# Loading the rotation table, the triangle and the last weights behind the fourth gather, on a language-model tower over 8 cores

## The chip, the cores and the metric
## The reference, cut to what matters
```python
def reference(x, t0, t1, t2, w0, w1, w2, wq, bq, ..., W_r, W_k, W_v, mu_r, mu_k):
    # x: [32, 512] token ids; three tables of width 256, 64, 16, by range of the id
    out = 0
    for i in range(3):                       # cutoffs 0, 5000, 15000, 25000
        mask = (x >= lo) & (x < hi)
        out = out + where(mask, tables[i][clip(x - lo)] @ weights[i], 0)   # to width 256
    h = out
    h = h + attn(layernorm(h))   # 16 heads of width 16, rotation by position, causal softmax
    h = h + ffn(layernorm(h))    # token shift, sigmoid(r) * (relu(k)^2 @ W_v)
    return h                     # [32, 512, 256]
```

## The kernel before, in words
Each core computes 4 sequences (b = 0 to 3) of 512 tokens, in 4 blocks (tb) of 128 tokens. The host joins the three tables into one of 25,002 rows of 336 floats (256 + 64 + 16), so that a token's row holds its entry and zeros beside it. A **gather** (`gather{tb}.{b}`, line 989, an indirect DMA issued by POOL) fetches the 128 rows of one block into `emb`; its completion counts on `gathered[tb]`. TensorE transposes a block in three parts against the identity `cst[:, 0, :]` (`E{tb}.{b}`, line 478), ScalarE copies it to `embT` (line 639), and two blocks are multiplied by `wtok` (`h0`, `h1`, 12 matmuls, line 489) and copied to `h` by ScalarE (line 647). The layer norm of half u is `s1u` on VectorE (lines 815 and 818), `p1u` on POOL (lines 999 to 1004) and `n1u` on ScalarE (line 731). `x0`, `x1` transpose the result (line 499), ScalarE and VectorE split it into a high and a low part (lines 654 and 889), `v0`, `v1` make the values (line 524), and `R0`, `I0`, `R1`, `I1` make q and k (line 511) from the split weights `wqkv_hi`, `wqkv_lo`, which ScalarE and VectorE make from `stage` (lines 735 and 870). VectorE rotates by the table `rope` (line 902, 758, 759). SP then copies the parts of q and k into the stacks `qs` and `ks` (`sh`, `sl`, line 340), and the first matmul of the scores, `M0.0` (line 426), waits for these copies. From there the steady state runs: maxima (M, with the causal mask `cst[:, 1:, :]`, line 834), exponentials (U, line 620), the product with the values (V, line 457), and the dense parts of each sequence between them.

**The order of the work is written out by hand**: `ORDER` has one list for each engine (SP, PE, ScalarE `act`, VectorE `dve`, POOL), and each engine takes its items strictly in turn; semaphores join them. The beginnings of the lists matter here. PE: `warm.0` (20 matmuls on zeros), `E0 E1 h0 E3 E2 h1`, then `E1` of the second sequence, `x0`, `E0` of the second sequence, `v0`, `x1`, `R0`, `I0`. VectorE, after some memsets: `vset idx kset wqkv s10 cast s11 x0 x1 R0 I0`. Its item `cast` (lines 849 to 862) waits for the constants' load, clears `mbf` and fills it with bf16 copies of parts of the identity and of the triangle `cst[:, TB, :]`. POOL: four gathers, `qset` (a memset of `qs`, 3.53 us), then gathers 0 and 1 of the second sequence (each waits for the transposes of its block), `p10`, gather 2, `p11`, gather 3.

**The loads** are all issued by SP, on one hardware queue (q1 in the profile): the ids, `cst` (320 KB: identity, 3 blocks of zeros, triangle), `wtok` in two parts (256 and 128 KB, the last with 48 rows of zeros), then `loadqkv` (line 303): q, k and v's weights (768 KB), their biases `bqk` (2 KB) and `rope` (512 KB). `loadrest` waits for the fourth gather (`gathered[TB - 1]`, line 309) and then issues the four other weight matrices of 256 KB each and three small arrays. The gathers are on q0, the software queue. Both queues are served by the same 16 DMA engines.

Of the kernel before, what the change touches and what calls it, by code (L numbers as in the profile page):

```python
# [16 lines left out]
P = 128  # L17
# [11 lines left out]
EW = E0 + E1 + E2  # L29
EC = (EW + P - 1) // P  # L30
ROWS = 25000
R64 = P // 2
# [36 lines left out]
    ),  # L69
# [78 lines left out]
def count_results():  # L148

    slot, place, turn = {}, {}, {}  # L150
    seen = dict.fromkeys(SLOTS, 0)
    for u in ORDER["pe"]:
        if len(u) == 3:
            unit = u[:2]
            slot[unit], place[unit], turn[unit] = u[2], len(place) + 1, seen[u[2]]
            seen[u[2]] += 1
    return slot, place, turn
# [5 lines left out]
def place(step, key):  # L163
    return PLACE.get((step, key), 0)

def tower(nc, ids, table, w_tok, w_qkv, b_qk, w_p, b_v, b_p, w_r, w_k, w_v, mu, cos_sin, consts, out):
    with ExitStack() as ctx:
# [67 lines left out]

        ids_in, tok_in, cst_in, qkv_in, rope_in, rest_in = (sem(f"{x}_in") for x in ("ids", "tok", "cst", "qkv", "rope", "rest"))
        gathered = [sem(f"gathered{j}") for j in range(TB)]
# [56 lines left out]
        def bank(step, key, e=0):  # L295

            return ps[SLOT[step, key]][:, e, :]

        def sync_part(sp, item, key):  # L300
            b = G = key
            g = G % NG
            if item == "loadqkv":
                sp.dma_start(stage, w_qkv.rearrange("(k p) c -> p k c", p=P)).then_inc(qkv_in, 16)
                sp.dma_start(bqk[:], b_qk).then_inc(qkv_in, 16)
                sp.dma_start(rope[:], cos_sin).then_inc(rope_in, 16)
            elif item == "loadrest":

# [11 lines left out]
            elif item[:2] in ("sh", "sl"):  # L320

                c, part = int(item[2]), int(item[1] == "l")
                if b == 0:
                    sp.wait_ge(stack_set, 2)
                if part == 0:
                    sp.wait_ge(qk_hi_done, KC * b + c + 1)
                else:
                    sp.wait_ge(qk_lo_done, KC * b + c + 1)

                if b > 0:  # L330
                    last = NG * (b - 1) + 2 * c + 1
                    sp.wait_ge(filled, max(place(f"M{k}", last) for k in range(NM)))
                    sp.wait_ge(filled, max(place(f"U{k}", last) for k in range(NE)))
                src = (qk_hi, qk_lo)[part]
                for k in range(3):
                    for s, (stack, of) in enumerate(((qs, Q_PART[k]), (ks, K_PART[k]))):
                        if of != part:
                            continue
                        for j in range(2):
                            sp.dma_start(stack[2 * k + j:P:8, HG * c:HG * c + HG, :].bitcast(F32),  # L340
                                         src[R64 * s:R64 * s + R64, c, j, :].bitcast(F32)).then_inc((hi_in, lo_in)[part][c], 16)
            elif item in ("mh", "ml"):

                j = int(item == "ml")
                if j == 0:
                    sp.wait_ge(max_hi_done, G + 1)
                else:
                    sp.wait_ge(*read_out("T", G))
                if G == 0:
                    sp.wait_ge(stack_set, 2)  # L350
                sp.dma_start(qs[KQK + j:P:R64, 2 * g:2 * g + 2, :].bitcast(F32), maxT[:, g % 2, j, :].bitcast(F32)
                             ).then_inc(max_in[g], 16)
            elif item in ("out0", "out1"):
                u = int(item[3])
                sp.wait_ge(fin_done[own(b)][u], turn(b) + 1)
                sp.dma_start(out[b][:, 2 * u:2 * u + 2, :], gate[own(b)][:, 2 * u:2 * u + 2, :]).then_inc(stored, 16)
            elif item == "yo":

                c = g // 2
                sp.wait_ge(y_out, G + 1)  # L360
                if G >= NG:

                    sp.wait_ge(hi_done[0]["y"], KC * (G // NG - 1) + c + 1)
                    sp.wait_ge(y_lo_done[c], G // NG)
                sp.dma_start(sums[:, g, :], y_raw[D:P:32, :]).then_inc(y_in[g], 16)
                for hd in range(HG):
                    row = 64 * (g % 2) + D * hd
                    sp.dma_start(y[row:row + D, c, :], y_raw[32 * hd:32 * hd + D, :]).then_inc(y_in[g], 16)
            elif item == "ro":
                sp.wait_ge(sums_done, G + 1)  # L370
                if G >= NG:
                    sp.wait_ge(inv_in[g], 16 * (G // NG))
                sp.dma_start(inv_dram[g].rearrange("h (q t) -> (h q) t", t=HG * T // P), inv_sums[:, g, :]).then_inc(inv_out[g], 16)
            elif item == "rb":
                c = g // 2
                sp.wait_ge(inv_out[g], 16 * (G // NG + 1))
                if G >= NG:
                    sp.wait_ge(y_norm, KC * (G // NG - 1) + c + 1)
                sp.dma_start(inv_rows[64 * (g % 2):64 * (g % 2) + 64, c, :],
                             inv_dram[g].unsqueeze(1).to_broadcast([HG, D, T])).then_inc(inv_in[g], 16)  # L380

        @block.sync
        def _(sp):
            sp.dma_start(ids_sb[:], ids).then_inc(ids_in, 16)
            sp.dma_start(cst[:], consts).then_inc(cst_in, 16)
            sp.dma_start(wtok[:, 0:EC - 1, :], w_tok[0:(EC - 1) * P, :].rearrange("(k p) c -> p k c", p=P)).then_inc(tok_in, 16)
            sp.dma_start(wtok[:, EC - 1, :], w_tok[(EC - 1) * P:EC * P, :]).then_inc(tok_in, 16)
            for item, key in ORDER["sp"]:
# [8 lines left out]

        def tensor_part(pe, item, key, *_):
            b = G = key
            g = G % NG  # L400
            if item[0] == "M":
# [3 lines left out]
                if k == 0:  # L405
                    if G == 0:
                        pe.wait_ge(cast_done, 1)
                    pe.wait_ge(hi_in[g // 2], 16 * 8 * (G // NG + 1))
# [61 lines left out]
            elif item[0] == "E":  # L470
                tb = int(item[1])
                slot_free(pe, item, key)
                if b == 0:
                    pe.wait_ge(cst_in, 16)
                    pe.wait_ge(emb_set, 1)
# [4 lines left out]
            elif item in ("h0", "h1"):  # L480
# [4 lines left out]
                for j in range(2):  # L485
                    tb = 2 * u + j
                    pe.wait_ge(*read_out(f"E{tb}", b))
                    for c in range(EC):
                        mm = pe.matmul(bank(item, key)[:, C * j:C * j + C], embT[:, tb, c, :], wtok[:, c, :],  # L489
                                       start=(c == 0), stop=(c == EC - 1))  # L490
# [78 lines left out]
            elif item in ("k0", "k1"):  # L569
# [5 lines left out]
                for c in range(KC):  # L575
                    for m, (w, x, k) in enumerate(products):
                        mm = pe.matmul(bank(item, key)[:, TH * c:TH * c + TH], w[:, k, P * c:P * c + P], x[:, k, TH * u:TH * u + TH],
                                       start=(m == 0), stop=(m == len(products) - 1))
                mm.then_inc(filled, 1)
            elif item == "warm":  # L580

# [15 lines left out]
        def _(pe):  # L597
            pe.wait_ge(warm_set, 1)
            for unit in ORDER["pe"]:
                tensor_part(pe, *unit)  # L600

        def scalar_part(act, item, key):
# [117 lines left out]
            elif item[0] == "n":  # L721

                j, u = int(item[1]) - 1, int(item[2])
                x, to = (h, xn) if j == 0 else (h1[own(b)], gate[own(b)])
                act.wait_ge(ln_shift[j], TB * b + 2 * u + 2)
                if b > 0 and j == 0:
                    act.wait_ge(filled, place(f"x{u}", b - 1))
                elif turn(b) > 0:
                    act.wait_ge(stored, 32 * b)
                for tb in (2 * u, 2 * u + 1):  # L730
                    act.activation(to[:, tb, :], x[:, tb, :], ACT.Identity, bias=ln[j]["shift"][:, tb:tb + 1],
                                   scale=ln[j]["rstd"][:, tb:tb + 1]).then_inc(ln_out[j][u], 1)
            elif item == "wqkv":
# [86 lines left out]
        def vector_part(dve, item, key):  # L820
# [28 lines left out]
            elif item == "cast":  # L849

                dve.wait_ge(cst_in, 16)
                dve.memset(mbf[:], 0.0).then_inc(cast_done, 1)
# [23 lines left out]
            elif item == "bias":  # L876
                dve.wait_ge(filled, place(item, key))
                dve.tensor_copy(bias_p[:], bank(item, key)[:, 0:C]).then_inc(emptied[SLOT[item, key]], 1)
                dve.tensor_scalar(mu_less[:], muc[:], -1.0, None, ALU.add).then_inc(mu_set, 1)
            elif item[0] == "s" and item[1] in "12":  # L880
                layer_norm(dve, int(item[1]) - 1, h if item[1] == "1" else h1[own(b)], b, int(item[2]))
# [196 lines left out]
```

## Time and profile before

| | us |
|---|---|
| median of 3 runs | 296.56 (295.84 to 298.77) |
| the profiled execution's own time | 296.25 |
| its span (slowest core, core 0) | 294.5 |
| spans of the 8 cores | 290.5 to 294.5 |
| busy on core 0: PE, VectorE, ScalarE, POOL | 255.5, 211.2, 173.5, 167.4 |

The span is from the first to the last instruction of a core; the profiled execution's time has 1.75 us around it. Everything below is in us from the span's start unless it says otherwise. In a row of a timeline the first number is the start, the second the length, and the bracket at the end tells how long the engine was idle before and what ended that. "SPq" is an instruction by which SP issues a DMA.

### The profile page before, as it was taken

How to read it: one execution, taken by the hardware profiler on the slowest of the kernel's cores; microseconds unless marked ns; L12 is line 12 of the kernel's file. 1: busy time of each engine (PE TensorE's matmuls, PEld its weight loads, DVE VectorE, ACT ScalarE, POOL GpSimd, SP SyncE). 2: the span in 40 equal slices, each digit the busy share in tenths (PEclk: the TensorE clock that was granted, in tenths of full speed). 3: DMA queues.
4: the chain of work that ended last, by engine and by line, in shares of the span. 5: the costliest groups of instructions: out<-in, count | busy, mean ns of one | idle time of the engine just before them, and what ended most of it. 6: DMA issues, size and time to landing. Idle time of an engine off the chain costs nothing.

```text
span 294.5 us, 5957 instructions; the slowest of 8 cores (290.5 to 294.5 us)
## 1 busy us (share of the span) xinstructions
PE 255.5 (87%) x2018; PEld 170.6 (58%) x2018; DVE 211.2 (72%) x531; ACT 173.5 (59%) x276; POOL 167.4 (57%) x211
## 2 busy tenths in 40 slices
PE   7077799898988989998899999998799998888884
PEld 3055578565444445466665686663547655557873
DVE  6026376899977866887788879977776977366774
ACT  1035356437385486466689765758736687875671
POOL 4624456955638627353787488276754884657310
PEclk9759999999999978999999999999669999999799
DMA  6987569731019325222411341251242121000013
GB/s 125 196 84 179 44 73 216 122 102 52 4 39 186 85 56 182 60 55 68 152 28 40 126 125 60 73 179 46 60 138 75 31 87 40 2 2 0 2 36 107
DMA packets 19571, 24.58 MB, mean 83 GB/s; under 512 B 6837, under 2 KB 10806, under 8 KB 19542
## 3 DMA queue, kind: packets, MB, share of 16 engines
q1 hardware_dynamic: 18774, 21.46, 25.9%
q0 software_dynamic: 768, 2.75, 9.5%
q8 instruction: 16, 0.26, 0.4%
q14 instruction: 13, 0.11, 0.1%
HBM read 7.42 MB, written 2.20 MB: 33 GB/s over the span
## 4 chain that ended last, share of the span: by engine, by line
PE 44%; DVE 14%; DMA 14%; ACT 9%; issue 6%; POOL 6%; SPq 5%; ACTq 0%; DVEq 0%; POOLq 0%
PE ps_pv L457 6%; SPq L340 5%; PE ps_L L566 4%; DMA emb<-in_table,row_id 4%; DMA qs<-qk_lo 4%; PE ps_L L511 4%; ACT probs L620 3%; DVE rot L902 3%; DMA inv_rows<-inv_dram 3%; DVE ps_B L834 2%; PE ps_A L489 2%; DMA inv_dram<-inv_sums 2%; PE ps_C L443 2%; PE ps_B L426 2%; POOL ln_rstd L1001 2%
## 5 line engine op out<-in xcount | busy, mean ns | idle before, releaser
L981 POOL TENSOR_SCALAR_AFFINE_SELECT probs<-probs 128x512 f32<-128x512 f32 x64 | 40.5, 647 | 44.6 <-ACT probs L620 44.5
L457 PE MATMUL ps_pv<-probs,vx 128*17 128x128 f32 (+3 forms) x512 | 46.0, 456 | 1.2 <-POOL probs L981 0.7
L620 ACT ACTIVATE probs<-ps_C 128x1024 f32<-128x1024 f32 (+2 forms) x35 | 29.3, 837 | 8.0 <-PE ps_C L443 7.8
L620 ACT ACTIVATE probs<-ps_B 128x1024 f32<-128x1024 f32 (+2 forms) x32 | 28.6, 893 | 8.3 <-PE ps_B L443 8.3
L620 ACT ACTIVATE probs<-ps_A 128x1024 f32<-128x1024 f32 (+2 forms) x29 | 26.4, 911 | 10.0 <-PE ps_A L443 9.9
L834 DVE CUSTOM_DVE_ANT_0 ps_A<-ps_A,cst 128x512 f32<-128x512 f32 (+1 forms) x46 | 28.1, 653 | 4.5 <-PE ps_A L426 4.5
L834 DVE CUSTOM_DVE_ANT_0 ps_C<-ps_C,cst 128x512 f32<-128x512 f32 (+1 forms) x44 | 26.9, 653 | 4.5 <-PE ps_C L426 4.4
L834 DVE CUSTOM_DVE_ANT_0 ps_B<-ps_B,cst 128x384 f32<-128x384 f32 (+1 forms) x38 | 22.9, 644 | 6.0 <-PE ps_B L426 5.9
L989 POOL DMA_INDIRECT emb<-in_table,row_id x16 | 16.0, 1001 | 17.1 <-PE ps_L L478 4.9
L457 PEld LDWEIGHTS ps_pv<-probs,vx 128*17 128x17 f32 x512 | 10.1, 96 | 17.3 <-issue 7.9
L805 POOL TENSOR_TENSOR mix_lo<-mix_k,mix_hi 128x512 fp32r<-128x512 f32 x9 | 11.6, 1290 | 11.9 <-ACT mix_hi L692 5.9
L443 PE MATMUL ps_C<-qs,ks 64*128 64x128 f32 (+3 forms) x90 | 15.9, 387 | 2.4 <-ACT probs L620 2.1
L834 DVE DVE_READ_ACCUMULATOR2_ANT rowmax<- 128x1 f32 x128 | 17.8, 139 | 0.0
L902 DVE SCALAR_TENSOR_TENSOR rot<-ps_L,bqk,rope 128x512 f32<-128x512 f32 x22 | 15.5, 744 | 3.2 <-PE ps_L L511 2.6
L765 POOL TENSOR_TENSOR qk_lo<-rot,qk_hi 128x1024 fp32r<-128x1024 f32 x6 | 14.2, 2372 | 4.5 <-ACT qk_hi L669 4.5
L627 ACT ACTIVATE y_raw<-ps_pv 128x512 f32<-128x512 f32 x16 | 9.5, 596 | 11.7 <-PE ps_pv L457 11.7
L426 PE MATMUL ps_B<-ks,qs 62*128 62x128 f32 (+3 forms) x94 | 15.0, 364 | 0.5 <-DMA qs<-qk_lo 0.5
L426 PE MATMUL ps_A<-ks,qs 62*128 62x512 f32 (+3 forms) x86 | 14.6, 372 | 0.9 <-DMA qs<-qk_lo 0.6
L443 PE MATMUL ps_A<-qs,ks 64*128 64x256 f32 (+3 forms) x82 | 13.1, 364 | 1.9 <-DVE rowmax L834 0.8
L443 PE MATMUL ps_B<-qs,ks 64*128 64x256 f32 (+3 forms) x84 | 14.0, 368 | 0.5 <-DVE rowmax L834 0.5
L426 PE MATMUL ps_C<-ks,qs 62*128 62x256 f32 (+3 forms) x76 | 13.9, 398 | 0.5 <-DVE rowmax L834 0.5
L443 PEld LDWEIGHTS ps_C<-qs,ks 64*128 64x128 f32 x90 | 8.5, 203 | 9.4 <-issue 4.2
(361 smaller groups left out, 693.0 us busy)
## 6 DMA issues: line engine op xcount, KB each, us to landing
qs<-qk_hi SPq DMA_DIRECT2D x32, 128.0 KB, 2.6
ks<-qk_hi SPq DMA_DIRECT2D x32, 128.0 KB, 2.6
ks<-qk_lo SPq DMA_DIRECT2D x16, 128.0 KB, 2.6
qs<-qk_lo SPq DMA_DIRECT2D x16, 128.0 KB, 2.6
y<-y_raw SPq DMA_DIRECT2D x48, 32.0 KB
inv_rows<-inv_dram SPq DMA_DIRECT2D x12, 128.0 KB
out_h<-gate SPq DMA_DIRECT2D x6, 256.0 KB, 2.2
probs<-in_w_qkv SPq DMA_DIRECT2D x1, 768.0 KB, 6.7
```

Of the source, the lines that this page charges most:

```text
L340: sp.dma_start(stack[2 * k + j:P:8, HG * c:HG * c + HG, :].bitcast(F32), src[R64 * s:R64 * s + R64, c, j, :].bitcast(F32)).then_inc((hi_in ...
L426: mm = pe.matmul(tiles[e][:, j, :], qs[R64 * e:R64 * e + KQK, hp, P * tb:P * tb + P], ks[R64 * e:R64 * e + KQK, hp, 0:width], start=not se ...
L443: mm = pe.matmul(bank(item, key, e)[:, width * j:width * j + width], ks[rows, hp, P * sbk:P * sbk + P], qs[rows, hp, P * sbk:T], start=(j ...
L457: mm = pe.matmul(ps_pv[32 * hd:32 * hd + D + 1, P * sbk:T], vx[par][:, sbk, HG * g + hd, :], probs[sbk][:, hd % 2, hd // 2, :], start=(sbk ...
L511: mm = pe.matmul(bank(item, key), w[:, k, col:col + P], x[:, k, :], start=(m == 0), stop=(m == len(products) - 1))
L566: mm = pe.matmul(bank(item, key)[:, C * j:C * j + C], x[:, k, P * tb:P * tb + P], w[:, k, :], start=(m == 0), stop=(m == len(products) - 1))
L620: act.activation(to, src, ACT.Exp, scale=SCALE).then_inc(emptied[SLOT[item, key]], 1)
L765: engine.tensor_tensor(qk_lo[:, c], rot[0][:], qk_hi[:, c].bitcast(F32), ALU.subtract).then_inc(qk_lo_done, 1)
L834: dve.tensor_tensor_reduce(out=src, in0=src, in1=mask[:, T - width:T], scale=1.0, scalar=LOWEST, op0=ALU.add, op1=ALU.max, accum_out=rowma ...
L902: dve.scalar_tensor_tensor(out=rot[m][:, j, :], in0=bank(item, key), scalar=bqk[:, 2 * c + j:2 * c + j + 1], in1=rope[:, m, :], op0=ALU.ad ...
L981: pool.affine_select(out=diag, in_=diag, compare_op=ALU.is_ge, fill=0.0, base=0, pattern=[[0, HG], [1, P]], channel_multiplier=-1).then_in ...
L989: pool.indirect_dma_start(out=emb[:, tb, 0:EW], out_offset=None, in_=table, in_offset=bass.IndirectOffsetOnAxis(ap=row_id[:, TB * b + tb:T ...
```

## The change
The triangle and the rotation's table leave the first loads. SP gets a new item `loadrope` between `loadqkv` and `loadrest`: it waits for the fourth gather, then loads `rope` (512 KB) and the triangle (64 KB, on a semaphore of its own, `tri_in`); `loadrest` follows. The identity (64 KB) is loaded where `cst` was, on `eye_in`. The three blocks of zeros of the mask are no longer loaded: VectorE clears them in `cast`, which now waits for the triangle too. The last part of `wtok` is loaded as 80 rows and not 128, and the matmuls against it use 80 rows. `M0.0` waits for the whole of `cast`. The diff also moves two pieces of code into functions and adds items that no list uses.
```diff
 ORDER = {
     "sp": (
-        "loadqkv.0 loadrest.0 sh0.0 sl0.0 neg.0 ...
+        "loadqkv.0 loadrope.0 loadrest.0 sh0.0 sl0.0 neg.0 ...
...
                 sp.dma_start(bqk[:], b_qk).then_inc(qkv_in, 16)
+            elif item == "loadrope":
+                sp.wait_ge(gathered[TB - 1], 16)
                 sp.dma_start(rope[:], cos_sin).then_inc(rope_in, 16)
+                sp.dma_start(cst[:, TB, :], consts[:, 1, :]).then_inc(tri_in, 16)
             elif item == "loadrest":
...
-            sp.dma_start(cst[:], consts).then_inc(cst_in, 16)
+            sp.dma_start(cst[:, 0, :], consts[:, 0, :]).then_inc(eye_in, 16)
...
-            sp.dma_start(wtok[:, EC - 1, :], w_tok[(EC - 1) * P:EC * P, :]).then_inc(tok_in, 16)
+            sp.dma_start(wtok[0:EL, EC - 1, :], w_tok[(EC - 1) * P:EW, :]).then_inc(tok_in, 16)
...
-                        pe.wait_ge(cast_done, 1)
+                        pe.wait_ge(cast_done, 2)
...
-                        mm = pe.matmul(bank(item, key)[:, C * j:C * j + C], embT[:, tb, c, :], wtok[:, c, :],
+                        n = P if c < EC - 1 else EL
+                        mm = pe.matmul(bank(item, key)[:, C * j:C * j + C], embT[0:n, tb, c, :], wtok[0:n, c, :],
...
             elif item == "cast":
-                dve.wait_ge(cst_in, 16)
+                dve.wait_ge(eye_in, 16)
+                dve.wait_ge(tri_in, 16)
+                dve.memset(cst[:, 1:TB, :], 0.0)
                 dve.memset(mbf[:], 0.0).then_inc(cast_done, 1)
```

## Rows read from the trace of the kernel before

**Rows 1.** The page's 40 slices: granted TensorE clock in tenths
```profile
PEclk9759999999999978999999999999669999999799
```

**Rows 2.** Spans and mean granted clock of the cores
```profile
core 0: 294.5 us, clock 0.947
core 1: 294.4 us, clock 0.954
...
core 3: 290.5 us, clock 0.958
```

**Rows 3.** Chain of waits, core 0, first 54 us: start, length, what
```profile
5.06 11.86 DMA emb<-in_table,row_id
...
17.92 4.13 PE ps_A L489 x12
...
33.34 1.64 PE ps_B L511 x6
...
53.83 0.50 PE ps_A L426 x2
```

**Rows 4.** DMA queues, 8.2 to 21 us
```profile
q0 software_dynamic: 233, 0.86, 66.1%
q1 hardware_dynamic: 387, 0.86, 30.1%
```

**Rows 5.** SP's DMA issues, start us and us, core 0
```profile
3.69 1.29 SPq L306 DMA_DIRECT2D rope<-in_cos_sin  x1
21.08 0.38 SPq L311 DMA_DIRECT2D probs<-in_w_p  x1
```

**Rows 6.** DMA issues up to 35 us: KB each, us to landing
```profile
probs<-in_w_qkv SPq DMA_DIRECT2D x1, 768.0 KB, 6.7
rope<-in_cos_sin SPq DMA_DIRECT2D x1, 512.0 KB, 16.3
...
bqk<-in_b_qk SPq DMA_DIRECT2D x1, 2.0 KB, 10.7
```

**Rows 7.** Gathers issued from 30 to 34 us: landing
```profile
DMA to landing us min/median/max: 6.2/6.7/6.7
```

**Rows 8.** DMA queues, 0 to 8.2 us: packets, MB, share of 16 engines
```profile
q1 hardware_dynamic: 877, 1.18, 65.8%
```

**Rows 9.** DMA queues, 8.2 to 17 us
```profile
q1 hardware_dynamic: 374, 0.83, 42.6%
```

**Rows 10.** POOL's timeline: the fourth gather
```profile
7.56 0.94 POOL L989 DMA_INDIRECT emb<-in_table,row_id  x1 [0.30 <-issue]
```

**Rows 11.** VectorE's timeline, core 0
```profile
23.75 0.27 DVE L852 MEMSET mbf<- 128x256 uint32 x1
...
25.67 0.23 DVE L862 CAST mbf<-cst 64x64 bf16<-64x64 f32 x1
27.15 0.75 DVE L815 BATCH_NORM_STATS2 ln_stats<-h 128x6 f32<-128x256 f32 x2 [1.25 <-ACT h L647]
```

**Rows 12.** VectorE's memset of ks, core 0
```profile
4.04 3.47 DVE L867 MEMSET ks<- 128x4096 f32 x1 [0.80 <-issue]
```

**Rows 13.** DMA queues, 21 to 23.5 us
```profile
q0 software_dynamic: 36, 0.15, 81.1%
q1 hardware_dynamic: 22, 0.02, 3.9%
```

**Rows 14.** DMA in all, 24 to 28.5 us
```profile
DMA packets 1357, 1.14 MB, mean 253 GB/s; under 512 B 364, under 2 KB 1330, under 8 KB 1357
```

**Rows 15.** SP's timeline, core 3: first load of the rest
```profile
20.40 0.38 SPq L311 DMA_DIRECT2D probs<-in_w_p  x1
```

**Rows 16.** VectorE's timeline, core 3: second statistics
```profile
25.72 0.75 DVE L815 BATCH_NORM_STATS2 ln_stats<-h 128x6 f32<-128x256 f32 x2 [1.25 <-ACT h L647]
```

**Rows 17.** Line 511 alone, 31 to 37 us, core 3 (PE, PEld, PEclk, DMA)
```profile
31.00:37.00 6.00, 3.00 (x12) 2.17 (x12) 1.00 0.48 70
```

**Rows 18.** Line 511 alone, 31 to 37 us, core 7
```profile
31.00:37.00 6.00, 4.58 (x12) 3.37 (x12) 0.72 0.62 80
```

More of the change, by code:

```diff
@@ L30 @@
 EC = (EW + P - 1) // P
+EL = EW - (EC - 1) * P
 ROWS = 25000
@@ L152, in count_results @@
     for u in ORDER["pe"]:
-        if len(u) == 3:
+        if len(u) == 3 and u[2] in SLOTS:
             unit = u[:2]
@@ L234, in tower @@
         minus_half = sb("minus_half", [P, TB])
-        ids_in, tok_in, cst_in, qkv_in, rope_in, rest_in = (sem(f"{x}_in") for x in ("ids", "tok", "cst", "qkv", "rope", "rest"))
+        ids_in, tok_in, eye_in, tri_in, qkv_in, rope_in, rest_in = (
+            sem(f"{x}_in") for x in ("ids", "tok", "eye", "tri", "qkv", "rope", "rest"))
         gathered = [sem(f"gathered{j}") for j in range(TB)]
@@ L297, in bank, with stack_copies @@
             return ps[SLOT[step, key]][:, e, :]
+        def stack_copies(engine, c, part, b, halves):
+            if b == 0:
+                engine.wait_ge(stack_set, 2)
+            engine.wait_ge((qk_hi_done, qk_lo_done)[part], KC * b + c + 1)
+            if b > 0:
+                last = NG * (b - 1) + 2 * c + 1
+                engine.wait_ge(filled, max(place(f"M{k}", last) for k in range(NM)))
+                engine.wait_ge(filled, max(place(f"U{k}", last) for k in range(NE)))
+            src = (qk_hi, qk_lo)[part]
+            for k in range(3):
+                for s, (stack, of) in enumerate(((qs, Q_PART[k]), (ks, K_PART[k]))):
+                    if of != part:
+                        continue
+                    for j in halves:
+                        engine.dma_start(stack[2 * k + j:P:8, HG * c:HG * c + HG, :].bitcast(F32),
+                                         src[R64 * s:R64 * s + R64, c, j, :].bitcast(F32)).then_inc((hi_in, lo_in)[part][c], 16)
         def sync_part(sp, item, key):
@@ L320, in sync_part @@
             elif item[:2] in ("sh", "sl"):
[L322 to L341, printed above, removed]
+                stack_copies(sp, int(item[2]), int(item[1] == "l"), b, (0, 1))
             elif item in ("mh", "ml"):
@@ L396, in slot_free, with tensor_part @@
                 pe.wait_ge(emptied[SLOT[unit]], v)
-        def tensor_part(pe, item, key, *_):
+        def tensor_part(pe, item, key, how=""):
             b = G = key
@@ L473, in tensor_part @@
                 if b == 0:
-                    pe.wait_ge(cst_in, 16)
+                    pe.wait_ge(eye_in, 16)
                     pe.wait_ge(emb_set, 1)
@@ L579, in tensor_part @@
                 mm.then_inc(filled, 1)
+            elif item[:4] == "fill":
+                if key > 0:
+                    pe.wait_ge(y_out, key)
+                for _ in range(int(how)):
+                    pe.matmul(ps_pv[:].rearrange("p (k t) -> p k t", t=P), warm[:], warm[:].unsqueeze(1).to_broadcast([P, TB, P]),
+                              start=True, stop=True, skip_group_check=True)
             elif item == "warm":
@@ L600, in _, with normalise @@
                 tensor_part(pe, *unit)
+        def normalise(engine, item, b):
+            j, u = int(item[1]) - 1, int(item[2])
+            x, to = (h, xn) if j == 0 else (h1[own(b)], gate[own(b)])
+            engine.wait_ge(ln_shift[j], TB * b + 2 * u + 2)
+            if b > 0 and j == 0:
+                engine.wait_ge(filled, place(f"x{u}", b - 1))
+            elif turn(b) > 0:
+                engine.wait_ge(stored, 32 * b)
+            for tb in (2 * u, 2 * u + 1):
+                shift, rstd = (ln[j][name][:, tb:tb + 1] for name in ("shift", "rstd"))
+                if engine is nc.scalar:
+                    step = engine.activation(to[:, tb, :], x[:, tb, :], ACT.Identity, bias=shift, scale=rstd)
+                else:
+                    step = engine.tensor_scalar(to[:, tb, :], x[:, tb, :], rstd, shift, ALU.mult, ALU.add)
+                step.then_inc(ln_out[j][u], 1)
         def scalar_part(act, item, key):
@@ L721, in scalar_part @@
             elif item[0] == "n":
[L723 to L732, printed above, removed]
+                normalise(act, item, key)
             elif item == "wqkv":
@@ L879, in vector_part @@
                 dve.tensor_scalar(mu_less[:], muc[:], -1.0, None, ALU.add).then_inc(mu_set, 1)
+            elif item[0] == "n" and item[1] in "12":
+                normalise(dve, item, b)
             elif item[0] == "s" and item[1] in "12":
@@ L1042 @@
     table[r2:r2 + len(t2), E0 + E1:EW] = t2
-    w_tok = np.concatenate([arr("L0_tok_w0"), arr("L0_tok_w1"), arr("L0_tok_w2"), np.zeros((EC * P - EW, C), f)], axis=0)
+    w_tok = np.concatenate([arr("L0_tok_w0"), arr("L0_tok_w1"), arr("L0_tok_w2")], axis=0)
     c_, j_, e_, d_, h_ = np.meshgrid(range(KC), range(2), range(2), range(8), range(4), indexing="ij")
@@ L1062 @@
     cos_sin = np.stack([np.cos(ang).astype(f).T[d_of], np.sin(ang).astype(f).T[d_of]], axis=1).astype(f)
-    consts = np.stack([np.eye(P, dtype=f)] + [np.zeros((P, P), f)] * (TB - 1) + [np.triu(np.full((P, P), MASKED, f), 1)], axis=1)
+    consts = np.stack([np.eye(P, dtype=f), np.triu(np.full((P, P), MASKED, f), 1)], axis=1)
     arrays = dict(ids=ids[0], table=table, w_tok=w_tok, w_qkv=w_qkv, b_qk=b_qk, w_p=arr("L0_attn_wp").T, b_v=b_v,
```

10 rows, old and new, of the table ORDER are left out of this document.

## The prediction
> **What bounds the kernel now.** I read the page first. TensorE is the busiest engine of the steady state, and its clock is low early on: the third of 40 slices has 5 tenths [rows 1]. That points at the start, which is all that this change touches. The spans of the cores come next: core 0 is slowest, core 1 is 0.1 us behind it, core 3 is 4 us faster [rows 2]; what one core gains is no use if core 1 gains less. Then the chain of waits of the first 54 us [rows 3]. The reader is to see that it runs from the second gather (issued 5.06, landed 16.92) through h0 (12 matmuls, 4.13 us at the low clock), the layer norms and R0 (33.34) to the first matmul of the scores, M0.0, at 53.83. No engine bounds this stretch: it is a chain of latencies, and its first link is 11.86 us of a gather. Last come SP's issues and the DMA queues in windows, and VectorE's timeline, because the change puts a new wait into VectorE's list.
>
> Why does that gather take 11.86 us? In the window 8.2 to 21 the 16 engines are full: q0, the gathers, has 66.1% and q1, the loads, 30.1% [rows 4]. What q1 still moves there is the biases and the rotation's table, which lands 16.3 us after its issue at 3.69 [rows 5, 6]. Three gathers issued at 30 to 34 us, with no loads beside them, take 6.2 to 6.7 [rows 7].
>
> **The gathers (gain).** The loads that stay ahead are 8 KB of ids, 64 identity, 256 + 80 `wtok`, 768 weights and 2 biases: 1,178 KB, or 1.21 MB. Before, q1 had moved 1.18 MB by 8.2 us [rows 8], so with the change it is empty at about 8.3, and the gathers have the engines to themselves. What q1 took after that goes: up to 17 us that is 42.6% of 8.8 us, 3.75 us [rows 9]; up to 21 it is 30.1% of 12.8, 3.85 us [rows 4]. The second gather then lands at 16.92 - 3.75 = 13.2 and the fourth, which releases SP at 21.08 [rows 5], at 17.2. From below: if the gathers' own packets are slow for another reason and only half of this comes back, the fourth lands at 19.1. From above: a gather needs 6.7 us, so the fourth, issued at 7.56 [rows 7, 10], lands no sooner than 14.3.
>
> If nothing else stood in the way, everything up to M0.0 would follow by 3.75 to 3.85 us, because each step from the second gather to M0.0 starts when the one before ends.
>
> **The triangle (loss).** `cast` stands in VectorE's list between `s10` and `s11`, and it now waits for the triangle. Before it started at 23.75, right behind `s10`, and ended at 25.90; `s11` started at 27.15, so it was hidden with 1.25 us to spare [rows 11]. Now the triangle is issued behind the table. SP issues the table at 17.2 for 1.3 us [rows 5] and the triangle at 18.5. When does it land? After SP's issue at 21.08 before the change, q1 moved only 0.02 MB up to 23.5, beside 81.1% of gathers of the second sequence [rows 13]; those gathers stand behind the fourth in the same way after the change. So some 2.4 us pass before q1 gets going. Then 512 + 64 KB, 0.59 MB, at the 253 GB/s of the weights that followed [rows 14] is 2.3 us, and I add 0.7 us for the gathers that are still in flight and for the completion. That is 5.4 us behind the fourth gather, at 22.6. From below 4.1 us (1.3 + 2.3 and half a microsecond, if the table starts at once); from above the 10.7 us that the biases took from issue to landing [rows 6], which is rival four. I take 5.4, from the nearest rows [rows 13, 14].
>
> `cast` itself gets longer by one memset of 384 columns: at 3.47 us for 4,096 columns [rows 12] that is 0.33 us, so 2.5 us in place of 2.15. It ends at 5.4 + 2.5 = 7.9 us behind the fourth gather, and `s11` can't start sooner. On core 0 `s11` started 6.07 us behind it (27.15 - 21.08), so it moves from 27.15 to 25.1: gain 2.05. But on core 3 it started 5.32 behind (25.72 - 20.40) [rows 15, 16], and so it is on six of the eight cores, core 1 among them (5.18 to 5.32); there the gain is 3.85 - (7.9 - 5.3) = 1.25 us. Behind `s11` in VectorE's list are `x0` (the low part, for which `v0` waits on TensorE) and so `x1` and R0: the whole chain waits with it.
>
> **What costs nothing.** The table is first used by the rotation behind R0's 1.64 us, near 33 after the change; it lands some 10 us sooner. The mask and `mbf` are first used at M0.0, 28 us behind `cast`, so its longer wait (`cast_done` 2) and the memset cost nothing there. `loadrest` comes 1.7 us later behind the fourth gather on SP and 2.3 us later in the queue, but the gather is 3.85 sooner; its weights are used only behind R0, and SP's next items, the copies of q and k, wait for R0 too. The identity is 64 KB in place of 320: sooner. The matmuls with 80 rows run over the same columns, so I take no change; at most the rows saved count in full, a third of 12 matmuls by 3/8, 0.5 us of 4.13, a gain. The second sequence's gathers wait for transposes that come 3.8 us sooner, and keep their place behind the fourth.
>
> **The sum.** Core 0: 294.5 - 2.05 = 292.45; core 1: 294.4 - 1.25 = 293.15 and so the slowest [rows 2]. The steady state behind M0.0 is the same work in the same order, so I let the shift pass through it whole. The span falls by 1.35, the profiled execution's 296.25 to 294.9, the median of 296.56 to **295.2 us**.
>
> **Rivals.**
> *1. The gathers come at their own pace.* For: q1 is empty at 8.3, and a later gather takes 6.7 us [rows 7]. Against: q0 alone held 66.1% of 12.8 us [rows 4], 8.5 us, for 0.86 MB, five gathers' worth, so 1.7 us for each, and four of them that begin at 8.3 are not through before 15.1 plus the completion. Then the fourth lands at 14.3, 2.9 sooner than in my sum; the triangle moves with it: 295.2 - 2.9 = 292.3.
> *2. The clock falls while TensorE waits for `s11`.* With the triangle's wait TensorE stands idle some 2.6 us more before `v0`. On core 7 the clock fell at that place already: the 12 matmuls of R0 and I0 took 4.58 us at 0.72 against 3.00 us at 1.00 on core 3 [rows 17, 18], 1.58 more. Then 295.2 + 1.6 = 296.8. Against: core 3 has the same waits there and kept its clock. The Trainium skill ("TensorE: Matmul & The Clock Gate", Part 1: The HAM clock gate) says that the clock is halved after an idle stretch; the rows of core 7 agree, and by that rule a longer wait makes it likelier.
> *3. Only half of q1's time comes back.* The fourth gather lands at 19.1 and the gain of 1.95 is less than the loss of 2.6: 0.65 us slower, 297.2. For: behind the fourth gather q0's packets stayed slow with q1 nearly silent, 0.15 MB in 81.1% of 2.5 us [rows 13]. Against: q1 did hold 30.1% of full engines.
> *4. The triangle starves (slower).* The 2 KB of biases, issued right behind the 768 KB that landed in 6.7 us, took 10.7 [rows 6]: small packets in q1 had to pass beside the gathers. If the triangle, behind the table, does the same, it lands at 18.5 + 10.7 = 29.2, 12.0 behind the fourth gather; `s11` then starts 14.5 behind it in place of 5.3, and 9.2 - 3.85 is a loss of 5.35: 301.9. The point from which it decides: a triangle that lands over 6.65 us behind the fourth gather (5.3 + 3.85 - 2.5) makes cores like core 1 slower than before. Against: only two gathers are in flight then, not four. The Trainium skill ("DMA: Bandwidth & Descriptors", Queues, rings and completion order) has each DMA engine take turns between the queues packet by packet; the two shares agree [rows 4], and by that rule the triangle, last in its ring, pays for every packet of the gathers that is left.
>
> **How the numbers follow.** My forecast 0.45 (295.2, between 294.2 and 296.0), rival one 0.17 (292.3), two 0.17 (296.8), three 0.12 (297.2), four 0.09 (301.9). The range leaves out four and the far end of one: 292.2 to 298.0. About 1%, 3 us, is what a measurement can tell from no change. Faster by more (below 293.6) is rival one and the lower tail of my own case, 0.23; slower by more (above 299.5) is rival four and a little of three, 0.11; the rest, 0.66, lies between.
>
> **What the profile after would show.** Right: q1 silent from 8.3 us until the fourth gather; TensorE's second transposes at 13.3 in place of 17.05; SP's table at 17.2; VectorE idle ahead of `cast` until a landing of `cst`, and `s11` right behind `cast`, not released by ScalarE's `h`; R0 1 to 2 us sooner, M0.0 by the same. Wrong: a second gather that lands after 15; `cast` that starts without a wait for DMA; a granted clock of 0.5 at R0; the shift at M0.0 not found again at the end.

## The result, and the profile after

The change made the kernel slower: 300.86 us as the median of 14 runs (298.54 to 308.51) against 296.62 us of 14 runs of the kernel before, ratio 1.0122 with a 95% interval of 1.0093 to 1.0150. The program has a second, slower state in some of its executions, and all ratios and intervals here are of the executions outside it; so the ratio makes the loss 3.6 us where the medians of all runs make it 4.2. I had forecast 295.2. The profiled execution took 302.19 us; its slowest core is now core 2:

```profile
core 0: 293.5 us, clock 0.953
...
core 2: 300.5 us, clock 0.938
core 3: 293.6 us, clock 0.946
```

Seven of the eight cores got slower and core 0, the slowest before [rows 2], 1.0 us faster; so everything below is compared as the mean of the eight cores, or on core 3. First the gathers. On core 0 the two queues from 8.2 us to the landing of the fourth gather (19.9) now stand so, where [rows 4] had 66.1% and 30.1%:

```profile
DMA packets 337, 0.93 MB, mean 80 GB/s; under 512 B 157, under 2 KB 157, under 8 KB 337
q0 software_dynamic: 242, 0.89, 94.2%
q1 hardware_dynamic: 95, 0.05, 1.5%
```

The loads are out of the way, as forecast, but on this core the gathers gained little from it: 0.89 MB in 94.2% of 11.7 us, where 0.86 MB had needed 66.1% of 12.8. Worked out from these shares, a packet of the gathers took 0.58 us before and 0.73 after. Core 0 is the extreme: in the kernel before it had the largest share of q1 and the shortest packets. On core 1 of that kernel q1 held less from 8.2 us to the landing of its fourth gather (20.64):

```profile
q1 hardware_dynamic: 387, 0.84, 23.7%
```

On the other six cores it was 17.9 to 21.2%. In the mean of the eight cores, the gathers' own engine time from 8.2 us to the landing of the fourth was 10.1 us before and 10.1 after, with packets of 0.66 and 0.74 us, and q1's was 2.9 us before. Next SP and VectorE on core 3, where [rows 15] had 20.40 for the landing of the fourth gather and [rows 16] 25.72 for `s11`:

```profile
18.99 0.33 SPq L328 DMA_DIRECT2D rope<-in_cos_sin  x1
19.37 0.71 SPq L329 DMA_DIRECT2D cst<-in_consts  x1
```
```profile
20.22 0.75 DVE L834 BATCH_NORM_STATS2 ln_stats<-h 128x6 f32<-128x256 f32 x2 [2.10 <-ACT h L676]
...
26.20 0.38 DVE L872 MEMSET cst<- 128x384 f32 x1 [4.95 <-DMA cst<-in_consts]
...
28.50 0.19 DVE L883 CAST mbf<-cst 64x64 bf16<-64x64 f32 x1
28.72 0.75 DVE L834 BATCH_NORM_STATS2 ln_stats<-h 128x6 f32<-128x256 f32 x2
```

The reader is to see the bracket of the second line, 4.95 us idle until the triangle landed, and that the last line has no bracket: `s11` is released by nothing but the end of `cast`. `cast` could start 7.2 us behind the fourth gather. Last, TensorE's clock from 27 to 36 us (columns: PE, PEld, VectorE, ScalarE, POOL busy, granted clock, DMA share, GB/s), core 3 of the kernel before and then of the changed one:

```profile
27.00:36.00 9.00, 6.84 (x39) 5.64 (x40) 3.46 (x6) 2.56 (x5) 4.81 (x8) 1.00 0.47 75
```
```profile
27.00:36.00 9.00, 4.43 (x21) 3.77 (x21) 3.81 (x15) 2.56 (x5) 4.45 (x7) 0.64 0.38 67
```

Before, two cores had a clock clearly below 1.0 in this window; now all eight do, with a mean of 0.64. The starts of the steps that matter, means of the eight cores in us, from the timelines of the profiled kernels (the clock is that of 27 to 36 us, the end is the span):

| kernel | ratio | 4th gather | `s11` | R0 | clock | M0.0 | end |
|---|---|---|---|---|---|---|---|
| before | 1 | 21.5 | 27.0 | 33.2 | 0.95 | 54.2 | 292.6 |
| changed | 1.0122 | 18.8 | 28.3 | 35.3 | 0.64 | 56.6 | 296.2 |
| cast_behind_x0 | 0.9962 | 18.4 | 24.1 | 30.5 | 0.94 | 52.5 | 291.1 |
| tri_early | 0.9993 | 19.1 | 24.9 | 31.1 | 0.98 | 54.1 | 293.6 |
| tri_early_128 | 0.9968 | 19.5 | 25.2 | 31.4 | 0.98 | 54.0 | 292.3 |
| tri_ahead_of_rope | 1.0019 | 18.9 | 26.4 | 32.9 | 0.71 | 54.9 | 293.2 |
| fill_clock | 1.0143 | 18.2 | 27.9 | 34.0 | 0.97 | 56.5 | 294.1 |
| zeros_only | 1.0084 | 21.0 | 27.0 | 33.2 | 0.93 | 55.1 | 294.3 |
| rope_late_only | 0.9946 | 18.9 | 24.4 | 30.9 | 0.93 | 52.3 | 290.6 |
| tri_late_only | 1.0103 | 20.3 | 27.5 | 33.9 | 0.84 | 55.7 | 293.6 |

One profiled execution of each stands behind all columns but the ratio, and from M0.0 to the end the mean over the cores differs by up to 2 us between profiles without a cause that I found. So the ratios decide and the columns explain.

### The profile page after: what moved, and what is told of

Read it like the earlier page. It is cut to its first block, busy times and chain, and to the rows that moved or that the text cites. A ratio compares the mean times of both kernels' runs of the same rounds, so it can differ in the third digit from the quotient of the medians.

```text
span 300.5 us, 5960 instructions; the slowest of 8 cores (293.5 to 300.5 us)
## 1 busy us (share of the span) xinstructions
PE 261.2 (87%) x2018; PEld 174.6 (58%) x2018; DVE 211.8 (71%) x532; ACT 173.6 (58%) x276; POOL 166.4 (55%) x211
## 3 DMA queue, kind: packets, MB, share of 16 engines
q0 software_dynamic: 768, 2.75, 10.7%
## 4 chain that ended last, share of the span: by engine, by line
PE 51%; DMA 13%; DVE 12%; ACT 7%; issue 6%; POOL 5%; SPq 4%; ACTq 0%; DVEq 0%; POOLq 0%
PE ps_pv L461 8%; PE ps_L L571 5%; PE ps_L L516 5%; DMA emb<-in_table,row_id 4%; DMA cst<-in_consts 3%; SPq L316 3%; PE ps_L L529 3%; ACT probs L649 3%; DVE rot L925 3%; PE ps_C L430 2%; DMA qs<-qk_lo 2%; DVE ps_B L853 2%; PE ps_A L430 2%; PE ps_B L447 2%; PE ps_C L571 2%
## 5 line engine op out<-in xcount | busy, mean ns | idle before, releaser
L649 ACT ACTIVATE probs<-ps_A 128x1024 f32<-128x1024 f32 (+2 forms) x29 | 26.4, 911 | 10.1 <-PE ps_A L447 10.0
L1012 POOL DMA_INDIRECT emb<-in_table,row_id x16 | 16.0, 999 | 13.6 <-PE ps_L L482 4.1
L1022 POOL TENSOR_SCALAR ln_var<-ln_mv 128x2 f32<-128x2 f32 x16 | 4.5, 280 | 19.1 <-DVE ln_mv L837 18.0
L626 ACT ACTIVATE xn<-h,ln_shift,ln_rstd 128x256 f32<-128x256 f32 x16 | 8.7, 595 | 10.1 <-POOL ln_shift L1027 10.1
```

Of the source, the lines that this page charges most:

```text
L649: act.activation(to, src, ACT.Exp, scale=SCALE).then_inc(emptied[SLOT[item, key]], 1)
L1012: pool.indirect_dma_start(out=emb[:, tb, 0:EW], out_offset=None, in_=table, in_offset=bass.IndirectOffsetOnAxis(ap=row_id[:, TB * b + tb:T ...
```

## The experiments

Theory A: the loss is VectorE's wait for the triangle, in its list ahead of `s11`, with the low clock behind it. Theory B: it is the late traffic itself, wherever `cast` stands.

**The wait, three ways.** `cast_behind_x0` moves the item to where VectorE is idle anyway:
```diff
-        "vset.0 idx.0 kset.0 wqkv.0 s10.0 cast.0 s11.0 x0.0 x1.0 R0.0 ...
+        "vset.0 idx.0 kset.0 wqkv.0 s10.0 s11.0 x0.0 cast.0 x1.0 R0.0 ...
```

> The changed kernel with VectorE's item cast moved from between s10 and s11 to between x0 and x1 (x1's low part waits for ScalarE there anyway, 4.5 us idle on the changed kernel). Theory A (the loss is VectorE's wait for the triangle ahead of s11, and the clock that falls in TensorE's idle time behind it): the second statistics start about 5.2 us behind the fourth gather, R0 near 31 in place of 34.2 to 36.9, M0.0 3 to 4 us sooner than in the changed kernel, time 293 to 295 us, ratio to before 0.985 to 0.995. Theory B (the loss is the table's and triangle's traffic beside the second sequence's gathers, wherever cast stands): R0 stays near 34 or later, ratio near 1.01.

`tri_early` leaves it in its place and loads the triangle at the start:
```diff
             sp.dma_start(cst[:, 0, :], consts[:, 0, :]).then_inc(eye_in, 16)
+            sp.dma_start(cst[:, TB, :], consts[:, 1, :]).then_inc(tri_in, 16)
...
                 sp.dma_start(rope[:], cos_sin).then_inc(rope_in, 16)
-                sp.dma_start(cst[:, TB, :], consts[:, 1, :]).then_inc(tri_in, 16)
```

> The changed kernel with the triangle (64 KB) loaded at the start, right behind the identity; the rotation's table stays behind the fourth gather, and cast stays ahead of s11. Theory A: cast starts right behind s10 with no wait for a DMA, s11 about 5.3 us behind the fourth gather, time 293 to 295 us, ratio 0.985 to 0.995. Theory B (the traffic of table and weights): ratio near 1.01, as in the changed kernel, since 512 of the 576 KB still come late.

`tri_ahead_of_rope` swaps the two issues in `loadrope`:
```diff
+                sp.dma_start(cst[:, TB, :], consts[:, 1, :]).then_inc(tri_in, 16)
                 sp.dma_start(rope[:], cos_sin).then_inc(rope_in, 16)
-                sp.dma_start(cst[:, TB, :], consts[:, 1, :]).then_inc(tri_in, 16)
```

> The changed kernel with the triangle issued ahead of the table, both still behind the fourth gather. Theory A: the triangle lands 2.5 to 4.5 us behind the fourth gather in place of 5.6 to 8.8, s11 5.3 to 7 us behind it, ratio 0.99 to 1.0. If the triangle waits mainly for the second sequence's gathers and not for the table ahead of it in its queue, it lands 5 us or more behind and the ratio stays at 1.0 to 1.01.

Measured: 0.9962 (0.9929 to 0.9994), 0.9993 (0.9956 to 1.0030) and 1.0019 (0.9981 to 1.0056). Moving one item of VectorE's list, with the same transfers issued behind the fourth gather, is worth 1.6%; theory B falls. In `cast_behind_x0` on core 3 `s11` is released by ScalarE again, and `cast` costs nothing between `x0` and `x1`:

```profile
23.75 0.75 DVE L834 BATCH_NORM_STATS2 ln_stats<-h 128x6 f32<-128x256 f32 x2 [3.38 <-ACT h L676]
...
25.48 0.69 DVE L912 TENSOR_TENSOR x_lo<-ps_C,x_hi 128x512 fp32r<-128x512 f32 x1 [0.69 <-ACT x_hi L683]
26.31 0.38 DVE L872 MEMSET cst<- 128x384 f32 x1
...
30.40 0.69 DVE L912 TENSOR_TENSOR x_lo<-ps_L,x_hi 128x512 fp32r<-128x512 f32 x1 [1.35 <-ACT x_hi L683]
```

But the gains of the first two stayed under what theory A had expected (0.985 to 0.995): R0 came 2.7 and 2.1 us sooner than before, and the time fell by 0.4% and 0.1%, where 2 us would be 0.7%. In `tri_ahead_of_rope`, `cast` started 4.6 us behind the fourth gather in the mean (3.1 to 6.7), in place of 7.0, and `s11` 7.5 us behind it. I had expected 2.5 to 4.5 us and a ratio of at most 1.0 if the wait was mainly for the table; so the table ahead is 2.4 us of the triangle's 7.0, and the larger part is something else.

**One part at a time, on the kernel before.** `tri_late_only` splits the constants' load and makes `cast` wait:
```diff
-            sp.dma_start(cst[:], consts).then_inc(cst_in, 16)
+            sp.dma_start(cst[:, 0:TB, :], consts[:, 0:TB, :]).then_inc(cst_in, 16)
...
                 sp.wait_ge(gathered[TB - 1], 16)
+                sp.dma_start(cst[:, TB, :], consts[:, TB, :]).then_inc(tri_in, 16)
...
                 dve.wait_ge(cst_in, 16)
+                dve.wait_ge(tri_in, 16)
```

> The kernel before with one edit: the triangle (64 KB, out of the same array with its zeros) is issued behind the fourth gather, ahead of the other weights, and cast waits for it ahead of s11 as in the changed kernel; the table and the zeros stay at the start. Theory A: the fourth gather lands near 21.5 as before, the triangle 3 to 5 us behind it (nothing stands ahead of it in its queue), s11 6 to 8 us behind it in place of 5.3, ratio 1.003 to 1.012. If the order of the loads matters and not the wait: 0.998 to 1.003.

`rope_late_only` moves only the table:
```diff
                 sp.dma_start(bqk[:], b_qk).then_inc(qkv_in, 16)
-                sp.dma_start(rope[:], cos_sin).then_inc(rope_in, 16)
...
                 sp.wait_ge(gathered[TB - 1], 16)
+                sp.dma_start(rope[:], cos_sin).then_inc(rope_in, 16)
```

> The kernel before with one edit: the rotation's table is issued behind the fourth gather, ahead of the other weights; the whole 320 KB of constants (zeros and triangle) and the 128 rows stay at the start. From the ratios so far (tri_early 0.9993 over zeros_only 1.0084) the late table alone is worth 0.9% and the late triangle costs 1.3%. Theory A with the parts adding up: ratio 0.988 to 0.994, R0 1 to 2 us sooner. If the collision of the copies with the gathers takes the whole gain (theory C in full): 0.997 to 1.003.

Measured: 1.0103 (1.0065 to 1.0142) and 0.9946 (0.9909 to 0.9982). The late triangle alone makes most of the loss. The late table alone is a gain of 1.6 us, the fastest version that computes the same result (beside cast_behind_x0 and tri_early_128, whose intervals overlap), and just short of the 0.988 to 0.994 that I had expected. The profile of `tri_late_only` holds only part of its 3.0 us: its fourth gather landed 1.2 us sooner than before, `s11` started 7.2 us behind it in place of 5.5, and M0.0 came 1.5 us later. In `tri_late_only` nothing stands ahead of the triangle in q1 behind the fourth gather, and still it took 6.6 us on core 3, from 19.13 to the memset that waited for it:

```profile
19.13 0.33 SPq L311 DMA_DIRECT2D cst<-in_consts  x1
```
```profile
25.73 0.27 DVE L855 MEMSET mbf<- 128x256 uint32 x1 [5.21 <-DMA cst<-in_consts]
```

The second gather of the second sequence, issued on this core at 15.73, was still in flight; the last number is its us to landing:

```profile
emb<-in_table,row_id POOLq DMA_INDIRECT x1, 9.6
```

It landed at 25.36 and the triangle at 25.54. On the seven cores for which the trace has both landings, the triangle landed 0.2 to 0.5 us behind this gather on six and 1.2 us on one. Over the eight cores the wait from SP's issue to `cast` is 3.2 to 6.9 us with a mean of 5.0, where the changed kernel had 5.6 to 8.8 with a mean of 7.0, counted from the fourth gather. So the 512 KB of table ahead of it account for some 2 us of the delay (2.4 by tri_ahead_of_rope), and 5 us are what a 64 KB load takes alone in its queue while the second sequence's gathers are in flight. In the changed kernel the triangle landed 1.6 to 3.5 us behind that gather, 2.4 in the mean of the six cores that have both. The Trainium skill ("DMA: Bandwidth & Descriptors", Queues, rings and completion order) lets each DMA engine take turns between the queues packet by packet; this agrees with it, as q1 moved 0.69 MB on core 3 from 19.1 to 25.6 us while the gathers held 49.5% of the engines, and no run here separates the turns from the length of the gathers' packets.

`zeros_only` has the zeros and the 48 rows cut and triangle and table loaded at the start; `rows80_only` and `memset_only` are its two halves:
```diff
 rows80_only, on the kernel before
-            sp.dma_start(wtok[:, EC - 1, :], w_tok[(EC - 1) * P:EC * P, :]).then_inc(tok_in, 16)
+            sp.dma_start(wtok[0:EL, EC - 1, :], w_tok[(EC - 1) * P:EW, :]).then_inc(tok_in, 16)
...
 memset_only, on zeros_only
-            sp.dma_start(wtok[0:EL, EC - 1, :], w_tok[(EC - 1) * P:EW, :]).then_inc(tok_in, 16)
+            sp.dma_start(wtok[:, EC - 1, :], w_tok[(EC - 1) * P:EC * P, :]).then_inc(tok_in, 16)
```

> The kernel before with only the zeros cut (no zero blocks of the mask and 80 rows of the last token weights loaded, zeros by memset, triangle loaded at the start), the rotation's table loaded at the start as before. 304 of the 816 KB are taken out of the first loads. Theory A: a smaller gain for the gathers (the fourth about 1 us sooner) and no new wait, ratio 0.995 to 1.0. If the memset or the matmuls over 80 rows cost something, the ratio is above 1.0.

> The kernel before with one edit: 80 rows of the last token weights are loaded and multiplied, not 128. zeros_only came out at 1.0084 with no new wait on its path. If the matmuls over 80 rows are the cause: ratio 1.005 to 1.01. If not: 0.998 to 1.002.

> zeros_only with the 128 rows back: identity and triangle loaded apart at the start, zeros by a memset of 0.38 us on VectorE between s10 and s11. If this part is the cause of the 0.8%: ratio 1.005 to 1.01; if not 0.998 to 1.002. If neither this nor rows80_only shows it, the 0.8% is how the starts fall and no single edit.

> tri_early (0.9993) with the 128 rows back. If the 80 rows cost something: 0.99 to 0.995; if not, 0.997 to 1.002.

Measured: 1.0084 (1.0049 to 1.0120), 1.0028 (0.9991 to 1.0064), 1.0034 (1.0002 to 1.0067), and `tri_early` with the 128 rows back 0.9968 (0.9933 to 1.0002). I had expected a gain from fewer bytes. There is none, and a small loss of some tenths of a per cent in each half. In zeros_only the fourth gather came at 21.0 against 21.5, `s11` and R0 when they did before, and M0.0 0.9 us later, behind copies of q and k that took longer on five of the cores. Neither half alone is clear of noise but for the edge of memset_only, and no mechanism is shown. Nor does the cost show everywhere: cast_behind_x0 has the 80 rows and the memset, rope_late_only has neither, and their ratios differ by 0.2%, within the intervals.

**Where the rest of the gain goes.** This part of the time is the copying of q and k. In tri_early R0 is 2.1 us ahead of before and M0.0 only 0.1. Between them SP issues the copies: from its first issue to M0.0 that took 13.6 us before (mean of the cores, 12.8 to 14.3) and 15.8 in tri_early. On core 6 of tri_early two issues of SP took 4.40 us, and M0.0 waited 3.51 us:

```profile
38.01 4.40 SPq L316 DMA_DIRECT2D qs<-qk_hi  x2
```
```profile
55.36 0.50 PE L430 MATMUL ps_A<-ks,qs 62*128 62x512 f32 x2 [3.51 <-DMA qs<-qk_lo]
```
```profile
q0 software_dynamic: 103, 0.32, 67.9%
q1 hardware_dynamic: 260, 0.44, 19.0%
```

The last two rows are the queues of this core from 38 to 46 us: gathers hold 67.9% of the engines for 0.32 MB. To test it, the gathers of the third sequence were made thin (16 floats per row instead of 336, so that sequence is computed from other embeddings), in both kernels:
```diff
+                ew = 16 if b == 2 else EW
-                pool.indirect_dma_start(out=emb[:, tb, 0:EW], out_offset=None, in_=table,
+                pool.indirect_dma_start(out=emb[:, tb, 0:ew], out_offset=None, in_=(table if b != 2 else table.rearrange("r (k e) -> (r k) e", e=16)),
```

> tri_early with the four gathers of the third sequence fetching 16 floats per row in place of 336, so the third sequence is computed from other embeddings. It takes 0.66 MB of q0's transfers out of the stretch in which SP copies q and k. In tri_early R0 came 1.8 us sooner than before on the mean of the cores, but M0.0 only about 0.1 us: the copies took 15.8 us from SP's first issue to M0.0 against 13.6. Theory C (the copies share the DMA engines with the third sequence's gathers, which have slipped together with them): here they take 12.8 to 13 us, M0.0 near 51, ratio 0.985 to 0.992. Theory D (the copies take longer for another reason, for example the weights' load): they stay above 15 us.

> The kernel before with the same thin gathers of the third sequence (computed from other embeddings). The comparison for tri_early_thin. Theory C: the copies of q and k take 12.8 us from SP's first issue to M0.0 in place of 13.6, M0.0 near 53.4, ratio 0.995 to 1.0; tri_early_thin is then 1.5 to 2 us faster than this one, which is the gain of the early gathers without the collision.

Measured: 0.9897 (0.9840 to 0.9954) and 0.9936 (0.9901 to 0.9972). With thin gathers the copies took 12.8 us on all eight cores of both kernels, and M0.0 came at 51.7 (mean) in tri_early_thin against 53.6 in before_thin. On core 6 of tri_early_thin M0.0 waited for no DMA, and q1 moved 1.32 MB from 38 to 46 us in place of 0.44:

```profile
51.01 0.50 PE L430 MATMUL ps_A<-ks,qs 62*128 62x512 f32 x2
```
```profile
q1 hardware_dynamic: 802, 1.32, 51.3%
q0 software_dynamic: 32, 0.01, 2.6%
```

The collision is shown: it costs the copies 0.9 us in the kernel before and 3.0 in tri_early. In time the early start is worth 0.4% without the collision and 0.1% with it; the intervals are too wide for more than the direction. The kernel before gained more from its thin gathers (0.6%) than I had expected (at most 0.5%) and than the copies' 0.9 us; what the rest is stays open.

`gather31_ahead` is cast_behind_x0 with the fourth gather of the second sequence issued sooner:
```diff
-        ... p10.0 gather2.1 p11.0 gather3.1 gather0.2 ...
+        ... p10.0 gather2.1 gather3.1 p11.0 gather0.2 ...
```

> cast_behind_x0 with the fourth gather of the second sequence put ahead of p11 in POOL's list (it waits only for TensorE's transposes of block 3, done by about 20 us), so it is issued near 23 us in place of 26 to 28. Theory C: the gathers of the third sequence land 1 to 2 us sooner, the copies take 13 to 14 us in place of 14.6, ratio 0.99 to 0.995. If its packets only delay the weights and p11 waits behind it, ratio 0.996 to 1.0.

Measured 0.9966 (0.9933 to 0.9999), the same as without it, with R0 0.9 us and M0.0 1.0 us later in the profile. No gain, where I had hoped for 0.990 to 0.995: an earlier issue of this gather brings nothing.

**The clock.** `fill_clock` keeps TensorE busy ahead of `v0` in the changed kernel, and `after_thin` and `fill_thin` are the changed kernel and fill_clock with the thin gathers, which take the collision away:
```diff
-        ... E0.1@A v0.0@C ...
+        ... E0.1@A fill.0.14 v0.0@C ...
```

> The changed kernel with 14 matmuls on zeros (0.29 us each at the high clock, 4 us in all) in TensorE's list ahead of v0, into the bank of the values' product, which nothing uses yet. It takes away only the low clock, not the wait. If the clock is part of the loss: granted clock 0.9 to 1.0 from 27 to 36 us in place of 0.5 to 0.7, v0 to the end of I0 some 3 us shorter, ratio 1.0 to 1.005. If the wait alone is the loss, the ratio stays at 1.01.

> The changed kernel with the thin gathers of the third sequence (16 floats per row, so that sequence is computed from other embeddings). Theory C: the copies take 12.8 us on all cores, and what is left against before_thin (0.9936) is the triangle's wait and the clock: R0 near 35.3, M0.0 near 55.5, ratio 1.002 to 1.010.

> fill_clock with the same thin gathers. fill_clock kept the clock at 0.9 to 1.0 and brought R0 about 1 us sooner and its products another 0.8, yet M0.0 came no sooner. Theory C (with the clock kept, the copies start sooner and then wait for the third sequence's gathers): here the copies take 12.8 us and M0.0 comes 1.5 to 2.5 us sooner than in after_thin, ratio 0.994 to 1.003. If the clock is worth nothing for another reason, it equals after_thin.

Measured: fill_clock 1.0143 (1.0091 to 1.0195), after_thin 1.0057 (1.0019 to 1.0095), fill_thin 1.0050 (1.0027 to 1.0072). The fill did what it should to the clock (0.97 in the mean of the cores, 0.86 to 1.00), here core 3 of fill_clock beside the 0.64 above:

```profile
27.00:36.00 9.00, 6.54 (x36) 4.55 (x35) 3.37 (x10) 2.57 (x5) 4.45 (x7) 1.00 0.46 76
```

It brought R0 1.2 us and M0.0 0.2 us sooner than in the changed kernel. Of the 1.2 us, 0.5 are an earlier `s11`, and 0.7 are the clock: from `s11` to R0 it is 6.2 us, as before the change, against 6.9. M0.0 came 1.1 us sooner in fill_thin than in after_thin, where I had expected 1.5 to 2.5. The time followed in neither pair. So the low clock lengthens the start, the copies take most of that back, and as a part of the 1.2% it is not shown. Why the 1.1 us of fill_thin do not reach the end stays open.

## Why the prediction was wrong, by its own steps

Two terms of its sum were mis-sized, the gathers' gain and the landing of the triangle, and together they turned a forecast gain of 1.25 us at `s11` on most cores into a loss of 1.3 us in the mean. Two more steps did not hold: that the rest costs nothing, and that the shift passes through whole.

*q1 empty at 8.3 us.* Right: 0.7 to 2.5% of the engines from there to the fourth gather, 1.5% on core 0.

*The gathers' gain.* The right mechanism, sized too high: the step that failed is the term of 3.75 us for the second and 3.85 us for the fourth gather, and as means of the cores 2.9 and 2.7 us were measured. I had read "what q1 took after that" on core 0 alone [rows 4, 9] and used it for every core. From 8.2 us to the landing of the fourth gather q1 held 30% of the engines there, but 17.9 to 23.7% on the other seven cores, which as time is 2.5 to 3.0 us, and 2.9 us in the mean of all eight. Up to 17 us it was 28.2 to 42.6%, 2.9 us in the mean. So what q1 took and what came back agree in the mean, though not core by core, where the fourth gather came 1.2 (core 0) to 4.8 us sooner. Core 1, which the sum made the slowest, had 23.7%, 2.95 us, and gained 2.6. Rival three, that half comes back, was nearer to the fourth gather's time by luck: the gathers' packets did get longer, but the time that q1 had held came back nearly whole. Rival one is out: it had the fourth gather at 14.3, which is sooner than its own estimate of 15.1 allowed, and none came before 17.9.

*The triangle.* The right mechanism, sized too low; this is the second step that failed, and it turned the sign. I said 5.4 us behind the fourth gather; `cast` could start after 7.0 in the mean (5.6 to 8.8). I had put 2.4 us in front and 2.3 us for the bytes of table and triangle, and only 0.7 for the gathers beside them. tri_late_only and tri_ahead_of_rope show that the bytes were the smaller part: the table ahead accounts for 2.0 to 2.4 us, near the 2.3 I gave the bytes, and the rest of the term, 3.1 us in my sum, is some 5. The term in front was read in a window on core 0 [rows 13], where it should have been the landing of the second sequence's gathers: in the kernel before, the second of them landed 2.3 to 4.6 us behind the fourth gather (six cores), in the changed kernel 2.6 to 6.1 (seven cores). I had named 6.65 us as the point from which cores like core 1 get slower, and the mean lay beyond it. Rival four, which I gave 0.09, had the sign and the place, with a price of 5.35 us that was too high: its 10.7 us came from the start, where four gathers came to be in flight.

*`cast` itself.* 2.5 us forecast, 2.5 measured.

*The sum at `s11`.* 7.9 us behind the fourth gather forecast, 9.5 measured, where it had been 5.5; 2.7 us less 4.0 us is a loss of 1.3, and `s11` moved from 27.0 to 28.3. Neither miss alone explains its size: with the gathers as forecast and the triangle as measured the loss is 0.2 us, with the gathers as measured and the triangle as forecast there is a gain of 0.3.

*The clock.* Rival two was right as a mechanism, and it was no alternative to the others: it came with the longer wait, on all eight cores. R0 is 2.1 us later where `s11` is 1.3 later, so the clock cost 0.7 us up to R0 and 0.2 more up to the first copy, where the rival's price was 1.6. That these reach the end is not shown.

*"Costs nothing."* A term put at nothing: the 80 rows and the zeros were taken at no change or a gain, because the columns stay the same; zeros_only measured 0.8% slower. This miss is about two thirds the size of the change's whole loss, though in the changed kernel it cannot be told apart from the wait.

*The shift passes through whole.* Wrong for gains: between R0 and M0.0 the copies meet the third sequence's gathers, and in the four versions that start them about 2 us sooner they take longer, by 0.3 us (rope_late_only), 1.0 (cast_behind_x0), 1.7 (tri_early_128) and 2.2 (tri_early). For losses the time went further than M0.0 did: 3.6 us by the ratio against 2.4, and in tri_late_only and zeros_only 3.0 and 2.5 against 1.5 and 0.9. It is not that the cores drifted apart. The spread of the eight spans is 6.3 us in the mean of 12 executions of the changed kernel and 5.9 us in 97 of the kernel before, and the mean span itself grew by 3.1 us. What adds some 1 us behind M0.0 stays open.

## What to carry to other kernels

A load that is moved out of the way must be followed to the first engine whose list waits for it, and its landing is to be taken from the landing of the traffic that it meets, not from bytes over a rate. A term that is used for the slowest of eight cores must be read on all of them, as the first one can be the extreme. A wait that is added in an in-order list belongs behind the last item that others need; here one move in VectorE's list turned 1.2% slower into 0.4% faster. And parts that seem one idea should be timed apart: table late -0.5%, triangle late +1.0%, zeros cut +0.8% (each against the kernel before).

## What the runs showed of the hardware that I had not expected

Gathers with the engines to themselves keep them full at a low rate: 80 GB/s at a DMA share of 96% (changed kernel, core 0, 8.2 to 19.9 us), against 253 GB/s for the weights [rows 14]. They slow whatever shares the engines: 64 KB took 5.0 us in the mean (3.2 to 6.9) and landed 0.2 to 0.5 us behind the last gather in flight on six of seven cores, and two issues of 128 KB held SP for 4.40 us where 1.29 us were usual. With the wait filled by matmuls, TensorE's granted clock from 27 to 36 us was 0.97 in the mean, where it had been 0.64, and nothing came of it in the time.
